# Two-layer graph and expert network on eight cores: the norm behind the first experts, and its two projections, one expert step later in groups 2 and 3

## What was changed

The table of steps for the work behind the experts moves by one step in all its entries. It is used in the second and third groups (g = 1 and 2); the last group has a table of its own, which stays.

```diff
-        POST_AT = {"stats": 1, "turn_behind": 4, "hi_behind": 4, "lo": 5, "a": 6, "b_behind": 6, "wh_behind": 7}
+        POST_AT = {"stats": 2, "turn_behind": 5, "hi_behind": 5, "lo": 6, "a": 7, "b_behind": 7, "wh_behind": 8}
         POST_AT_LAST = {"stats": 1, "turn": 4, "hi": 4, "lo": 4, "b": 5, "wh": 6}
```

## The program it belongs to

```python
x = x + gnn0(layernorm(x), adj)          # masked attention, 2048 x 128
x = x + moe0(layernorm(x))               # 8 experts, two per row, gelu
x = x + gnn1(layernorm(x), adj, W, a)    # graph attention
x = x + moe1(layernorm(x))               # 8 experts, two per row, relu

def moe0(t):
    out = t
    for e in range(8):
        out = out + combine[:, e:e+1] * (gelu(t @ w1[e] + b1[e]) @ w2[e] + b2[e])
    return out

def gnn1(h, adj, W, a):
    Wh = h @ W
    e = leaky_relu(Wh @ a[:128] + (Wh @ a[128:]).T)
    return elu(softmax(where(adj > 0, e, -9e15)) @ Wh)
```

## The kernel as it stood

| | before |
|---|---|
| time, median of 3 runs | 258.63 us (258.39 to 258.76) |
| the profiled execution's own time | 258.58 us |
| its span on the slowest core | 256.7 us |
| TensorE busy over the span | 234.6 us (91%) |
| VectorE, ScalarE, GpSimd busy | 77%, 60%, 47% |
| second group of experts, 163.90 to 182.90 us: TensorE, VectorE busy | 18.15, 14.10 of 19.00 us |
| third group, 182.90 to 201.90 us: TensorE, VectorE busy | 17.38, 13.91 of 19.00 us |

### One profiled run, no edit

The page is one execution under the profiler, slowest core; times in us unless marked ns, Lnnn a source line. Parts: engine busy times, 40 slices in busy tenths (PEclk is TensorE's granted clock), DMA queues, the critical chain, the costliest instruction groups (busy, mean ns, idle before and its releaser), DMA issues. The chain is left out here.

```text
span 256.7 us, 4869 instructions; the slowest of 8 cores (255.6 to 256.7 us)
## 1 busy us (share of the span) xinstructions
PE 234.6 (91%) x1579; PEld 160.4 (62%) x1579; DVE 198.6 (77%) x622; ACT 153.2 (60%) x266; POOL 121.5 (47%) x168
## 2 busy tenths in 40 slices
PE   1999789999999998999989999999989989799795
PEld 1756547787777766777767644444534534696694
DVE  1988999888989899998968369788489477747553
ACT  1456677567676875768676684544535727763451
POOL 2799999766566898564010601562463060300100
PEclk9999999999999999999999999999999999999999
DMA  6974656264443504860000000000000000000000
GB/s 161 285 240 167 245 186 210 124 246 167 163 166 111 193 26 163 274 220 1 3 0 0 4 0 0 3 0 1 3 1 0 1 0 3 1 3 0 0 3 20
DMA packets 6798, 21.78 MB, mean 85 GB/s; under 512 B 1491, under 2 KB 4214, under 8 KB 4470
## 3 DMA queue, kind: packets, MB, share of 16 engines
q1 hardware_dynamic: 6624, 21.28, 24.6%
q10 hardware_dynamic: 150, 0.20, 0.4%
HBM read 21.35 MB, written 0.13 MB: 84 GB/s over the span
## 5 line engine op out<-in xcount | busy, mean ns | idle before, releaser
L461 POOL TENSOR_SCALAR mask_slot<-slotA 128x256 bf16<-128x256 int32 x56 | 65.1, 1162 | 22.2 <-DVE mx L507 19.1
L548 ACT ACTIVATE pT<-bank 128x512 f16<-128x512 f32 x64 | 38.0, 597 | 30.7 <-PE bank L530 30.4
L570 PE MATMUL bank<-pT,v 128*128 128x256 f16 x384 | 51.4, 273 | 0.0
L543 DVE TENSOR_TENSOR pT<-bank,pT 128x512 f16<-128x512 f32 x64 | 42.8, 684 | 9.0 <-ACT pT L548 8.0
L486 PE MATMUL bank<-xT,tT 128*128 128x512 f16 x192 | 44.1, 379 | 0.3 <-DVE tT L399 0.3
L530 PE MATMUL bank<-ident,z 128*128 128x128 f32 x256 | 38.4, 274 | 4.8 <-DVE pT L543 4.0
L570 PEld LDWEIGHTS bank<-pT,v 128*128 128x128 f16 x384 | 37.5, 98 | 3.8
L530 PEld LDWEIGHTS bank<-ident,z 128*128 128x128 f32 x256 | 29.6, 140 | 10.7 <-issue 5.9
L841 PE MATMUL bank<-hid_ring,w2a 128*128 128x512 f32 x64 | 33.7, 611 | 2.4 <-DVE hid_ring L830 2.2
L507 DVE CUSTOM_DVE_ANT_0 z<-bank,mask_slot 128x512 f32<-128x512 f32 x56 | 35.2, 683 | 0.6
L816 ACT ACTIVATE hid_ring<-bank,b1a 128x512 f32<-128x512 f32 x32 | 21.9, 687 | 19.3 <-PE bank L809 18.9
(11 more groups left out here) (220 smaller groups left out, 372.8 us busy)
## 6 DMA issues: line engine op xcount, KB each, us to landing
slotA<-in_adj SPq DMA_DIRECT2D x16, 1024.0 KB, 6.3
x<-in_x SPq DMA_DIRECT2D x4, 256.0 KB, 5.2
w1b_raw<-in_w1b SPq DMA_DIRECT2D x1, 1024.0 KB, 10.3
w2b<-in_w2b SPq DMA_DIRECT2D x1, 1024.0 KB, 12.3
raw<-in_w1a SPq DMA_DIRECT2D x1, 512.0 KB, 7.6
w2a<-in_w2a SPq DMA_DIRECT2D x1, 512.0 KB, 7.5
raw<-in_wqkv ACTq DMA_DIRECT2D x1, 192.0 KB, 4.6
out<-x SPq DMA_DIRECT2D x1, 128.0 KB, 1.8
```

The lines of the kernel that those rows point to most:

```text
L461: return eng.tensor_scalar(mask_of(n)[:, cols], adj_slot[:, n % ADJ_RING, cols], 0.0, MASKED, ALU.is_le, ALU.mult)
L543: eng.tensor_tensor(pT16[:, u // 2, keys, 1, rows], src, pT16[:, u // 2, keys, 0, rows], ALU.subtract).then_inc(A.s[f"spilled{q % 2}"], 1)
L548: eng.activation(pT16[:, u // 2, keys, 0, rows], src, ACT.Copy).then_inc(A.s["spilled_hi"], 1)
L570: mm = pe.matmul(bank[6 + w][:, 0:PAIR * P], v16[:, j, s, :], pT16[:, w, j, t, :], start=j == 0 and n == 0, stop=j == TILES - 1 and n == 2)
```

## Expected

TensorE was taken to set the pace in both groups. Waits of 1.0 + 0.8 + 2 x 0.95, less 0.7, gave 3.0 us; 0.4 us for gates made 3.4 us over 258.63: 262.0 us, range 260.2 to 263.8.

## Timing with the edit

Change in run time: +1.6%.

| | before | after |
|---|---|---|
| time, median | 258.71 us (258.39 to 258.78) | 262.74 us (262.27 to 264.02; five runs); 262.87 us over all six |
| ratio after to before | | 1.0161, 95% interval 1.0144 to 1.0178 |
| the profiled execution's own time | 258.58 us | 262.27 us |
| its span on the slowest core | 256.7 us | 260.4 us |
| TensorE busy over the span | 234.6 us (91%) | 235.2 us (90%) |

The account below looks back on a forecast made before the run.

Parts of the forecast that it names:

- TensorE's order carries every wait to the end: In the second and third groups TensorE is nearly always busy; any wait put into its in-order stream moves the end.
- 0.95 us of idle TensorE per group ahead of Wh: Wh waits for ScalarE's 1.26 us evictions of b behind one 0.38 us spread: 0.9 to 1.0 us idle in each group.
- 0.8 us more because b no longer fills TensorE's time in the second group: Second group: the b projection (0.81 us on TensorE), now behind expert 7's product, no longer fills anything; 0.8 us more.
- 1.0 us of waits for VectorE up to expert 7 in the second group: Second group: later statistics delay weighing 3, GpSimd's centring delays the gates' power, the small product waits longer; 1.0 us together.
- 0.7 us kept of the third group's 1.16 us wait at expert 2, less 0.4 us for the gates: Third group: later statistics remove TensorE's 1.16 us wait but delay weighing 3; about 0.7 us kept, some 0.4 us lost for gates.
- the forecast's 1.9 and 1.5 us: 1.9: the 2 x 0.95 of waits at Wh; 1.5: the other terms, 1.0 + 0.8 less 0.7, plus 0.4 for gates.

## Review

### Why the prediction was right, and where its terms were off

The kernel went from 258.71 to 262.74 us (262.87 us over all six runs). The main cause is the place of the Wh projection. It is one of two products of TensorE for the second attention layer; the other, the b projection, writes the same PSUM bank, and Wh must wait until ScalarE has evicted b. After the change only one spread (TensorE's short product that spreads a gate over the partitions) stood between the two, in a closing step that has no expert's product in it, and TensorE waited 1.14 us in the open for ScalarE's 1.27 us eviction, once in each of two groups. Moving the two projections alone cost 2.54 us; taking the wait away from the changed kernel, by putting other work between b and Wh, gave 2.83 us back. The second cause is the norm's statistics on VectorE, one step later: putting them back alone gave 1.62 us. The remaining moves of the change (the norm's turning with the subtraction behind it, its split into high and low halves, a small product with the vector a), taken together, gave 0.17 us back, which is within the spread of the runs. The sum of the three steps is 3.99 us of the 4.03 us.

The forecast was 262.0 us, 3.4 us slower, and slower for these reasons. Term by term:

- **TensorE's order carries every wait to the end: held.** The last group lasted 17.17 us before and 17.16 after; nothing of the delay was caught up. The next group's hidden layer did not start until the waiting Wh projection had. The Trainium skill, on its page "TensorE: Matmul & The Clock Gate" (Part 2, what happens when a matmul is issued), states that only weight loads are pulled ahead and matmuls stay in program order; the trace agrees, with that hidden layer starting at 184.45, behind Wh at 183.77.
- **0.95 us of idle TensorE per group ahead of Wh: right, a little small.** It was 1.14 us each time, 2.28 us in place of 1.9. The forecast took the eviction less the spread's 0.38 us, and little more; in the trace the spread starts before the b projection's record has ended and runs only 0.22 us beyond it, and 0.03 us ahead of the eviction and 0.06 us behind it come on top.
- **0.8 us more because b no longer fills TensorE's time in the second group: this step failed.** With the projections alone moved, the second group grew by 1.26 us, of which 1.14 is the wait at Wh; expert 7's product, which b had stood in front of, started 0.53 us earlier in the group, so b left no gap of its own size behind. The term counted work that only changed its place as if it were lost time.
- **1.0 us of waits for VectorE up to expert 7 in the second group: too small.** Beyond the wait at Wh, the second group grew by 2.61 - 1.14 = 1.47 us, of which the later statistics are 1.18. The wait for expert 3 came as worked out (0.50 us forecast and measured), and GpSimd's centring did come in front of its power for the gates: the power began at 173.71, as the centring ended, 1.15 us later in the group than with the statistics put back, and expert 6's product then waited 0.61 us. The small product's wait rose from 0.42 to 0.79 us. This term and the one before it were 1.8 us together; that the two errors nearly cancel is luck.
- **0.7 us kept of the third group's 1.16 us wait at expert 2, less 0.4 us for the gates: near in sum, wrong in its parts.** Beyond the wait at Wh the group became 0.19 us shorter (0.95 - 1.14), against a forecast of 0.3 us shorter. The wait at expert 2 did vanish, and against the kernel with the statistics put back 0.57 us of it were still won at expert 5's product. But the gates' power came 0.30 us later in the group, behind the centring, and expert 6's product waited 0.62 us for VectorE; the whole lead was lost and 0.30 us more (20.90 against 20.60 us). So the gates cost 0.87 us and not 0.4, and the later statistics win nothing here. What shortened the group were the other moves: with the statistics put back it was 0.65 us over before, less than the 1.14 us of its wait at Wh. Which of those moves did it (turning and subtraction, halves, small product, or the projections) was not run apart, except that the projections alone account for 0.11 of these 0.49 us.

By the trace, 2.28 us are the waits at Wh and 1.28 us the rest of the two groups, 3.56 us in all; the forecast's 1.9 and 1.5 us are near to both. The mechanism was right, but the second part is near because terms that were too large and too small met. The profiled executions differ by 3.69 us and the medians by 4.03 us. That no run moved GpSimd's centring alone leaves one thing open: that the centring holds up the power is read from the trace, and not shown by an experiment.

### What to carry to other kernels

When a chain that runs beside the main work goes engine A, engine B, engine A, what counts is how much other work of A stands between its two parts, not in which numbered step they are. Moving both by one step keeps their distance in steps, but a closing step that lacks the main product is worth less: here it held one product of 0.38 us against an eviction of 1.27 us. By the kernel's text the Wh projection reads nothing that the eviction writes; only the shared PSUM bank makes it wait. A bank of its own was not tried. And a wait that is taken away by moving work behind the waiting product is won only as long as no later product needs what that work now holds up: here 0.57 us were won at expert 5 and lost again at expert 6, because the moved statistics brought GpSimd's centring in front of its power for the gates.

### What the runs showed of the hardware

VectorE's small sum for the gates (128x4, one input) took 1.16 us in the second and third groups, where its neighbours of that size took 0.16 to 0.19 us. In the changed kernel it began at 174.82 and ended at 175.98, while GpSimd's addition of two 128x512 tiles ran from 174.68 to 175.95; in all five kernels, in both groups, the sum ended 0.02 to 0.03 us behind the addition. Earlier in the kernel before, the same sum ran behind the same power with no addition beside it, and took 0.17 us:

```profile
156.81 0.17 DVE L686 TENSOR_SCALAR gm_sum<-gm_e 128x4 f32<-128x4 f32 x1 [0.16 <-POOL gm_e L718]
```

The Trainium skill, on its page "SBUF — State Buffer" (Who interferes with whom), states that GpSimd and some VectorE instructions share a port pair that whoever starts first keeps for its whole instruction; the trace agrees in that the sum, which began second, ended 0.03 us behind the addition. No run here took the addition away from these two groups, so the port is the likely reason and is not shown to be it. It matters to this change: the later the gates' power, the later this addition and the sum beside it, and with the sum the weighing of expert 6.
